# Moving the value products of key tiles 2 and 3 of the causal attention units into the next unit

## What was changed

For causal layers the products of key tiles 2 and 3 are both issued at item 3 of the next unit, right before `shift_t`, which also stands at item 3. The products of tiles 0 and 1 keep items 5 and 9. Since the results of tile 2 now live on into the next unit, its exponentials go to a third, half-sized buffer; those of tile 3 go to the first 128 columns of buffer 1, which tile 1 does not use. The copy of bank 4 moves from item 3 to item 4. The first attention layer, which isn't causal, keeps its order.

```diff
--- before.py
+++ after.py
@@ -91,6 +91,11 @@
     return 2 + (g * NI[L] + i) % 2
 
 
+def p_at(L, kt):
+
+    return [(0, 0), (1, P), (2, 0), (1, 0)][kt] if LAYERS[L]["causal"] else (kt % 2, 0)
+
+
 def kt_end(L, kt):
 
     return max(i for i, (t, _) in enumerate(ST_ITEMS[L]) if t == kt) + 1
@@ -144,7 +149,12 @@
 ACT_PREP = {True: {0: ["xts"], 4: ["q0"], 6: ["q1"], 8: ["v", "k0"], 9: ["k1"]},
             False: {0: ["xts"], 1: ["q"], 3: ["k"], 4: ["q1"], 5: ["v"], 6: ["k1"]}}
 CASTS = {True: ["q0", "q1", "k0", "k1"], False: ["q", "k", "q1", "k1"]}
-SHIFT_T_AT, O_OUT_AT, O_T_AT, O_NORM_AT, AO_T_AT, AO_OUT_AT = 3, 3, 6, 7, 9, 10
+SHIFT_T_AT, O_T_AT, O_NORM_AT, AO_T_AT, AO_OUT_AT = 3, 6, 7, 9, 10
+O_OUT_AT = [4 if c["causal"] else 3 for c in LAYERS]
+
+
+LEFT_PV = [(3, (2, 3)) if c["causal"] else (1, (3,)) for c in LAYERS]
+PV_AT = [{5: (0,), 9: (1,)} if c["causal"] else {5: (0,), 9: (1,), 13: (2,)} for c in LAYERS]
 
 Y_AT, Y_SUM_AT, Y_STATS_AT = (1, 1), (1, 4), (1, 6)
 
@@ -396,7 +406,7 @@
         RB = SA[:, :, 0:T]
         VST = sb("VST", [P, NT, P])
         VA = sb("VA", [P, NT, H, VW])
-        PT = [sb(f"PT{i}", [P, GH, T]) for i in range(2)]
+        PT = [sb(f"PT{i}", [P, GH, T if i < 2 else T // 2]) for i in range(3)]
         M = [sb(f"M{i}", [P, NT * GH]) for i in range(2)]
         MR = sb("MR", [P, NT * GH])
         MS = [sb(f"MS{i}", [P, NT, PARTS, GH], BF16) for i in range(2)]
@@ -1300,14 +1310,15 @@
                         q0 = q_from(L, kt)
                         w = T - q0
                         act.wait_ge(st_ready, item(L, b, g, i) + 1)
-                        at_least(act, pv_done, u * NT + kt - 1)
-                        a.activation(PT[kt % 2][:, js[0]:js[-1] + 1, q0:T],
+                        at_least(act, pv_done, (u - 1) * NT + kt + 1 if c["causal"] else u * NT + kt - 1)
+                        to, col = p_at(L, kt)
+                        a.activation(PT[to][:, js[0]:js[-1] + 1, col:col + w],
                                      tiles(bank[st_bank(L, g, i)][:, 0:w * len(js)], len(js)), ACT.Exp,
                                      scale=c["scale"]).then_inc(exp_done, 1)
                         if prep:
                             for what in places[LAYERS[prep[0]]["rope"] is not None].get(i, ()):
                                 prep_act(*prep, what)
-                        if prev and prev[2] % 2 and i == O_OUT_AT:
+                        if prev and prev[2] % 2 and i == O_OUT_AT[L]:
                             o_out(L, u - 1, g - 1)
                         if follow and i == shift_at(L, b, g) + 1:
                             m_out(*follow)
@@ -2292,8 +2303,9 @@
                         at_least(pe, o_evac, half(L, b, g))
                     pe.wait_ge(v_placed, u + 1)
                 pe.wait_ge(exp_done, item(L, b, g, kt_end(L, kt)))
+                at, col = p_at(L, kt)
                 for j in range(GH):
-                    r = mm(bank[4][32 * j:32 * (j + 1), q0:T], VA[:, kt, v_slot(L, g, j), :], PT[kt % 2][:, j, q0:T],
+                    r = mm(bank[4][32 * j:32 * (j + 1), q0:T], VA[:, kt, v_slot(L, g, j), :], PT[at][:, j, col:col + T - q0],
                            start=(kt == 0 and g % 2 == 0), stop=(kt == NT - 1 and g % 2 == 1), skip_group_check=True)
                 r.then_inc(pv_done, 1)
 
@@ -2362,11 +2374,11 @@
                             at = PE_PREP[LAYERS[prep[0]]["rope"] is not None]
                             if i in at:
                                 prep_pe(*prep, at[i])
-                        if prev and i == 1:
-                            values(*prev, NT - 1)
-                        for kt in range(NT - 1):
-                            if i == min(kt_end(L, kt) + 1, NI[L] - 1):
-                                values(L, b, g, kt)
+                        if prev and i == LEFT_PV[L][0]:
+                            for kt in LEFT_PV[L][1]:
+                                values(*prev, kt)
+                        for kt in PV_AT[L].get(i, ()):
+                            values(L, b, g, kt)
                         if follow and i == shift_at(L, b, g):
                             if L == 0:
                                 late_freed(b, g)
@@ -2401,7 +2413,8 @@
                                 rank(FEEDS[L], at["rank"][b, g, i])
                 sequence(L, unit)
                 if ends_chain(L):
-                    values(L, NB - 1, NG - 1, NT - 1)
+                    for kt in LEFT_PV[L][1]:
+                        values(L, NB - 1, NG - 1, kt)
                     o_t(L, NB - 1, NG - 1, U(L, NB - 1, NG - 1) + 1, True)
 
             def last_ao(L):
```

## The computation

```python
def attention(x, Wq, Wk, Wv, Wo):           # once per layer; details of rope, grouping, ALiBi left out
    q, k, v = split_heads(x @ Wq), split_heads(x @ Wk), split_heads(x @ Wv)
    scores = einsum('bhqd,bhkd->bhqk', q, k) * scale
    scores = where(causal, scores, -inf)     # 512 x 512 for each of 4 sequences and 16 heads
    p = softmax(scores, axis=-1)
    return einsum('bhqk,bhkd->bhqd', p, v).reshape(B, S, 128) @ Wo
```

## Where the time went without the edit

| | before |
|---|---|
| median of 3 runs | 1240.94 us (1238.89 to 1241.02) |
| profiled execution | 1238.74 us, span 1236.9 us |
| TensorE busy | 1067.9 us (86%) |
| VectorE busy | 841.1 us (68%) |
| ScalarE busy | 674.6 us (55%) |
| mean granted TensorE clock | 0.953 |
| chain that ended last | PE 53%, DVE 15%, issue 11%, ACT 6%, DMA 6% |
| in the window 480 to 830 us: weight loads of `score_t` waiting for the exponential | 40.0 us, 56 times |
| in the same window: PE itself idle before `score` for the maxima | 5.6 us |

### Its profile

How to read it: one execution, slowest core, us unless ns; L and a number is a source line. 1 busy time by engine, 2 the same in 40 slices (tenths; PEclk the granted TensorE clock), 3 DMA queues, 4 the chain that set the end, 5 groups by cost and what they waited for, 6 DMA issues and landing times.

```text
span 1236.9 us, 24498 instructions
## 1 busy us (share of the span) xinstructions
PE 1067.9 (86%) x7640; PEld 551.7 (45%) x7640; DVE 841.1 (68%) x2519; ACT 674.6 (55%) x1313; POOL 403.4 (33%) x675
## 2 busy tenths in 40 slices
PE   3478998988889977798999999998988788999876
PEld 1313232322267654354555555554655344555455
DVE  5987877788455556677778777784433666868656
ACT  2216767765754433555656666566555155666643
POOL 5612232223405424431332331326244334221111
PEclk8669999999999989999999999999999589999998
DMA  7235453531112251432332421211233221221001
GB/s 190 79 78 182 143 174 116 189 93 38 42 52 80 80 158 38 134 106 73 115 90 62 170 76 53 70 51 47 67 107 113 74 66 51 74 87 38 2 1 34
DMA packets 100054, 108.03 MB, mean 87 GB/s; under 512 B 10722, under 2 KB 86850, under 8 KB 99688
## 3 DMA queue, kind: packets, MB, share of 16 engines
q1 hardware_dynamic: 83608, 91.92, 24.5%
q0 software_dynamic: 4160, 8.53, 2.5%
q10 hardware_dynamic: 12160, 6.03, 1.6%
HBM read 55.20 MB, written 50.33 MB: 85 GB/s over the span
## 4 chain that ended last, share of the span: by engine, by line
PE 53%; DVE 15%; issue 11%; ACT 6%; DMA 6%; POOL 5%; DVEq 3%; POOLq 1%; SPq 1%; ACTq 0%
PE bank L2296 11%; PE bank L2281 10%; PE bank L2265 8%; DVE M L1709 4%; PE bank L2241 3%; DMA KS<-scr_k 3%; DVE masked_scores L1706 2%; PE bank L2519 2%; PE bank L2283 2%; PE bank L2493 2%; PE bank L2497 2%; ACT PT L1304 2%; PE bank L2112 1%; POOL SHARED L1124 1%; PE bank L2504 1%
## 5 line engine op out<-in xcount | busy, mean ns | idle before, releaser
L1304 ACT ACTIVATE PT<-bank 128x512 f32<-128x512 f32 (+1 forms) x784 | 425.9, 568 | 296.6 <-PE bank L2283 212.0
L2265 PE MATMUL bank<-KS,QS 125*128 125x512 bf16 (+3 forms) x1024 | 315.2, 336 | 48.3 <-DVE M L1706 17.2
L2281 PE MATMUL bank<-QS,KS 128*128 128x512 bf16 (+3 forms) x1024 | 305.9, 326 | 19.1 <-ACT PT L1304 11.5
L1709 DVE TENSOR_REDUCE M<-bank 128x1 f32<-128x512 f32 (+2 forms) x400 | 260.2, 684 | 89.4 <-PE bank L2265 44.4
L1706 DVE CUSTOM_DVE_ANT_0 masked_scores<-bank,maskw 128x384 bf16<-128x384 f32 (+1 forms) x384 | 229.7, 621 | 91.0 <-PE bank L2265 81.3
L2296 PE MATMUL bank<-PT,VA 128*32 128x512 f32 (+3 forms) x2048 | 213.7, 490 | 1.4 <-ACT PT L1304 1.0
L2281 PEld LDWEIGHTS bank<-QS,KS 128*128 128x128 bf16 x1024 | 99.9, 99 | 217.3 <-ACT PT L1304 146.1
L2265 PEld LDWEIGHTS bank<-KS,QS 125*128 125x128 bf16 x1024 | 101.5, 100 | 137.1 <-DVE M L1709 43.7
L2283 PE MATMUL bank<-identb,maskw 128*128 128x128 bf16 x768 | 149.3, 221 | 0.0
L992 POOL CAST MS<-M 128x16 bf16<-128x16 f32 x64 | 13.4, 210 | 278.3 <-DVE M L1709 278.3
L825 POOL TENSOR_TENSOR RSTD<-MS,neg_half 128x4 f32<-128x4 f32 x40 | 41.9, 1048 | 189.4 <-DVE MS L1482 111.2
(11 more groups left out here) (309 smaller groups left out, 1543.3 us busy)
## 6 DMA issues: line engine op xcount, KB each, us to landing
scr_q<-PQ SPq DMA_DIRECT2D x48, 384.0 KB
QS<-scr_q SPq DMA_DIRECT2D x64, 288.0 KB
scr_k<-PK SPq DMA_DIRECT2D x24, 384.0 KB
KS<-scr_k SPq DMA_DIRECT2D x32, 288.0 KB
slots_x<-XSB SPq DMA_DIRECT2D x32, 256.0 KB, 4.4
XSB<-slots_x SPq DMA_DIRECT2D x92, 64.0 KB
slots_y<-YSB ACTq DMA_DIRECT2D x20, 256.0 KB, 2.4
MW<-in_m_w SPq DMA_DIRECT2D x9, 392.0 KB
```

Source lines behind the costliest of these rows:

```text
L1304: a.activation(PT[kt % 2][:, js[0]:js[-1] + 1, q0:T], tiles(bank[st_bank(L, g, i)][:, 0:w * len(js)], len(js)), ACT.Exp, scale=c["scale"]) ...
L1709: v.tensor_reduce(M[g % 2][:, t * GH + js[0]:t * GH + js[-1] + 1], tiles(src[:, 0:kl * len(js)], len(js)), AX_X, ALU.max, negate=True).the ...
L2265: r = mm(s, QS[0:ROWS_SHIFT, g * GH + j, t * P:(t + 1) * P], KS[0:ROWS_SHIFT, kv_slot(L, g, j), 0:kl], start=True, stop=not by_pe)
L2281: r = mm(s, KS[:, kv_slot(L, g, j), kt * P:(kt + 1) * P], QS[:, g * GH + j, T - w:T], start=True, stop=not causal)
```

## A guess before measuring

The prediction took TensorE as the limit where the change acts: 20 us saved, less 7 us for exponentials and 7 us for the bank 4 copy, leaving about 7 us. It forecast 1234 us, range 1223 to 1243 us.

## Measured

Change in run time: +0.29%.

| | before | after |
|---|---|---|
| median | 1238.89 us (1233.54 to 1243.18, 33 runs) | 1242.02 us (1236.83 to 1249.61, 33 runs) |
| ratio of the times | | 1.0029, 95% interval 1.0018 to 1.0041 |
| profiled execution | span 1236.9 us | 1244.57 us, span 1242.8 us |
| granted TensorE clock, mean | 0.953 | 0.951 |

A forecast was written before the change was run, and what follows sets the result against it.

The forecast's parts named there:

- Step 1: TensorE, per unit: a narrow-matmul visit costs about 0.24 us beside its work; three instead of five save about 0.43 us.
- The rival by which products and transposes don't share a shape: Merged visit on TensorE: transposes need another array shape than the products, so only 11 us are saved; no separate chance given.
- Step 2: All causal units: the saving per unit, about 0.43 us, over 48 units makes 20 us.
- Step 3: Item 1 without its product: scores wait for the exponential two items earlier, 0.15 to 0.2 us in some 36 units, 7 us.
- Step 4: Tile 0's product waits about 0.6 us for the later bank 4 copy in 12 units without projections filling the gap: 7 us.
- Step 5: Units that wait for VectorE or DMA gain nothing from the saving; no size given.
- The burst that starves VectorE once: Item 3: the longer run of products on TensorE leaves VectorE without work once; no size given.
- The way to a slower kernel that was named: Products and transposes share no shape, 11 us saved; later copy and burst cost more every second unit: near 1245 us.

## Afterwards

### Why the prediction was wrong

It said 1234 us, 0.4% below the 1238.89 us measured over 33 runs and 0.6% below the 1240.94 us of the first three; measured was a kernel 0.29% slower (interval 0.18% to 0.41%). The 1242.02 us lie inside its range of 1223 to 1243 us, but on the other side of the kernel before. The size of the saving was right; what is given back was not.

**Main cause.** Merging the products of key tiles 2 and 3 with the transposes saves about 20 us of TensorE (0.45 us in each of 48 units), and the change gives all of it back, mostly in two waits of TensorE that it makes itself. The first is for the bank 4 copy. Moved behind the exponential of item 4, the copy keeps TensorE idle 13.2 us in 22 places; with the copy alone put back to item 3 the kernel took 0.9948 of the time before instead of 1.0029. Part of that wait comes from GpSimd: held by its V copy till the moved products are done, it delays the cast of Q and, behind it, the bank 4 copy. With the V copy alone moved the ratio was 1.0003 (0.9984 to 1.0022). The second wait is for the stack loads of the next sequence. Queued behind the loads of the maxima's rows, they became 0.68 us late; with these alone ahead in the queue the kernel took 0.9929, of which 0.25% was to be had without the change (0.9975). With all three edits and the products still merged it took 1221.81 us beside 1242.29, ratio 0.984. The third edit adds little there: with the bank 4 copy back at item 3, items 4 and 5 of the g = 0 units are as long (2.95 us in the unit read) whether the V copy is moved or not.

**Step 1, each time TensorE leaves the 128-column scores for a group of narrow matmuls (a visit) costs about 0.24 us beside the work, and two of five such visits go away, 0.43 us a unit: right.** Measured was 0.45 us (both products and the transposes take 1.08 us instead of 1.53). Two visits at 0.24 us make 0.48 us; where the 0.43 comes from is not said. From the first product to the transposes 0.67 us pass, of which the 384 columns are 0.63 us at the prediction's 1.64 ns a column, so next to nothing (0.04 us) is left for a change between them. The rival by which products and transposes don't share a shape would have saved 0.24 us only. The Trainium skill, TensorEngine Tiling, section Key Properties, says that changing the tiling mode, not just the tile, drains TensorE; by that rule fewer changes save time, and the trace agrees with the 0.45 us.

**Step 2, over 48 units that is 20 us: right as a gross sum.** 0.45 us in 48 units are 21.6 us. The net gain with the three edits, 1.6% or about 20 us, is another sum: some 3 us of it belong to the queue order alone, and it also holds what shorter or longer waits for VectorE and GpSimd give and take.

**Step 3, without the product at item 1 a score waits 0.15 to 0.2 us for the exponential two items back, in some 36 units, 7 us: nearly right for a unit, about twice too high in all.** Item 2 grew by 0.12 to 0.15 us in the g = 0, 2 and 3 units of the sequence read, but by 3.3 us over 46 units.

**Step 4, the copy of bank 4 costs 0.6 us in 12 units, where no projection fills the gap, 7 us in all: wrong in its count.** In the 12 units with g = 2 it fits: TensorE's idle time ahead of the product of tile 0 is 0.52 us in most of them and 6.8 us in all, and items 4 and 5 became 0.7 us longer in the one read. But ten g = 0 units, most of them with projections, pay 6.4 us more. In the order of ScalarE the copy stands behind the exponential of item 4 and behind the cast of Q, and in the unit read that cast waits 0.57 us for GpSimd. So TensorE waited in 22 places instead of 12, 13.2 us instead of 7.

**Step 5, units that wait for VectorE or DMA gain nothing: the step that failed.** It took those waits for a ceiling that stays where it is, and gave it no price. For the DMA the wait grew, from 9.2 to 14.9 us. The stack loads were just in time before, with no wait in a g = 3 unit. They stand in one queue behind the loads of the maxima's rows, whose source, the transposes, now follows the merged visit. Item 0 of the g = 3 unit grew from 0.49 to 0.94 us, that of the g = 0 unit from 1.35 to 1.80. The runs with the queue order changed, with and without the change, put about 9 us on it, give or take 4. As an estimate, 20 us saved less these 9, less 10 in place of 7 for the copy (the 0.81% that putting it back gave) and less 3 for step 3 come out 2 us slower; measured were 3 to 4 us.

**The burst that starves VectorE once** had no price in the prediction and doesn't show as a loss: TensorE's waits for the masked maxima fell from 15.5 to 9.3 us between 480 and 1175 us.

**What was not seen at all: GpSimd.** Its V copy waits for the last product of the sequence before. When that product moved from item 1 to item 3, the rotation of Q behind the copy was held: the copy waited 3.27 us instead of 1.06 in the unit read. GpSimd's waits for a product ahead of a V copy rose from 13.0 us (11 times) to 52.6 us (20 times) over the run. Moving the copy alone took item 4 of that kind of unit from 2.55 to 1.86 us. As far as the lengths of items 4 and 5 show, it costs TensorE time only by way of the bank 4 copy, as told under the main cause.

The Trainium skill, TensorE: Matmul & The Clock Gate, in the table at its head, calls the queues of ScalarE, VectorE and GpSimd strictly first in, first out. The two orders above behave so in this trace: the bank 4 copy starts at 692.32 us behind a cast that waited 0.57 us, although the product that it copies was done by 690.32 us, when the V copy that waits for the same product began.

**The way to a slower kernel that was named** (no shared shape, 1245 us) is not what happened, although the time is near; the visit lengths fit a shared shape, and the loss lies in the waits.

### What to carry to other kernels

When work of the engine that sets the pace is moved later in the order, list all that waits for it (here a copy out of its bank, a copy over its weights, and the DMA behind the next operation), and follow each wait to what stands behind it on the same engine or queue. A load that shows no wait in the profile may be just in time; here a saving of 0.45 us was met by a load 0.68 us later. In this kernel the moved products were worth their saving only when their followers got new places as well: the same merge was 0.3% slower by itself and 1.6% faster with three followers moved, 0.25% of it from a queue order that also helps without the merge. Then ask which of the repairs is still needed: one of the three lost its effect once another was made.

### What the runs showed of the hardware that was not expected

- Four bf16 transposes with 12 weight columns follow the f32 products into 32-column strips with almost no gap (first product of 16 at 723.50, transposes at 724.17, next score at 724.49: 0.67 us for columns estimated at 0.63), while between the 128-column scores and either of them 0.09 us more pass on entry. On exit from the products about 0.15 us is an estimate, what is left of their 0.36 us at 128 columns and 0.99 us at 512 when the columns are taken off. The granted clock was 1.00 of full speed in both stretches read.
- Units repeat to 0.01 us in many kernels (the g = 1 unit took 9.81 or 9.82 us in all eight kernels with the merge), so that the length of single units separates causes of 0.1 us where the interval of the whole run is 0.2% wide or more.
